# Cross-attention and routed FFN on eight cores: the last tile's logits from unnormalised tokens, unit products in TensorE's waits, and earlier spreading of queries

**Trace summary.** How to read it: one execution, slowest core, us unless ns; L and a number is a source line. 1 busy time by engine, 2 the same in 40 slices (tenths; PEclk the granted TensorE clock), 3 DMA queues, 4 the chain that set the end, 5 groups by cost and what they waited for, 6 DMA issues and landing times.

```text
span 160.0 us, 4063 instructions; the slowest of 8 cores (154.8 to 160.0 us)
## 1 busy us (share of the span) xinstructions
PE 137.8 (86%) x1676; PEld 90.3 (56%) x1676; DVE 84.8 (53%) x280; ACT 82.9 (52%) x139; POOL 10.2 (6%) x22
## 2 busy tenths in 40 slices
PE   0379678999599999999999999999989995969990
PEld 0255445665486766676767467666544543457760
DVE  1376611287615189258885147487238786568001
ACT  3002495667547388866757857474534618470000
POOL 6103000000000003000030000011000011000000
PEclk9999999999879999999999999999999998699998
DMA  3899973999995778899989500009999999200000
GB/s 46 232 281 395 319 288 87 291 295 297 341 318 226 241 264 269 210 308 312 376 215 332 219 4 2 0 4 289 320 298 328 308 335 408 85 0 4 0 4 25
DMA packets 7293, 34.30 MB, mean 214 GB/s; under 512 B 846, under 2 KB 3062, under 8 KB 5606
## 3 DMA queue, kind: packets, MB, share of 16 engines
q1 hardware_dynamic: 6838, 33.66, 65.7%
q10 hardware_dynamic: 432, 0.33, 0.8%
HBM read 33.93 MB, written 0.06 MB: 212 GB/s over the span
## 4 chain that ended last, share of the span: by engine, by line
PE 79%; ACT 7%; DMA 5%; issue 4%; DVE 3%; SPq 1%; ACTq 0%; DVEq 0%
PE PS L847 14%; PE PS L858 14%; PE PS L928 14%; PE PS L874 10%; PE PS L891 7%; PE PS L1104 7%; DMA ctx_tail<-in_ctx 5%; PE PS L900 5%; PE PS L967 2%; PE PS L913 1%; ACT p_sb L397 1%; PE PS L935 1%; ACT room_h L372 1%; PE PS L1010 1%; ACT room_k L378 1%
## 5 line engine op out<-in xcount | busy, mean ns | idle before, releaser
L397 ACT ACTIVATE p_sb<-PS,sc_bias,sc_scale 125x896 f32<-125x896 f32 (+1 forms) x24 | 26.3, 1097 | 19.6 <-PE PS L874 19.4
L618 DVE TENSOR_SCALAR p_sb<-p_sb 125x896 f32<-125x896 f32 (+1 forms) x24 | 15.0, 626 | 34.9 <-ACT p_sb L397 34.8
L847 PE MATMUL PS<-ctx_tail,wk_raw 128*128 128x376 f32 x64 | 26.0, 535 | 1.3 <-DMA ctx_tail<-in_ctx 0.9
L858 PE MATMUL PS<-wv_raw,ctx_tail 128*125 128x256 f32 (+1 forms) x96 | 26.1, 410 | 0.0
L928 PE MATMUL PS<-w_slots,ownT 128*64 128x384 f32 x112 | 22.0, 526 | 0.8 <-ACT room_q L431 0.5
L874 PE MATMUL PS<-q_bd,room_k 32*125 32x112 f32 (+1 forms) x384 | 17.7, 294 | 3.3 <-issue 1.9
L858 PEld LDWEIGHTS PS<-wv_raw,ctx_tail 128*125 128x125 f32 (+1 forms) x96 | 18.0, 200 | 4.3 <-issue 0.8
L372 ACT ACTIVATE room_h<-room_h 128x1124 f32<-128x1124 f32 x16 | 18.2, 1138 | 0.0
L847 PEld LDWEIGHTS PS<-ctx_tail,wk_raw 128*128 128x128 f32 x64 | 12.5, 207 | 8.1 <-issue 2.9
L874 PEld LDWEIGHTS PS<-q_bd,room_k 32*125 32x125 f32 (+1 forms) x384 | 13.3, 185 | 5.6 <-issue 2.3
L891 PEld LDWEIGHTS PS<-p_sb,room_v 125*32 125x32 f32 (+1 forms) x768 | 10.9, 109 | 9.7 <-issue 8.8
(11 more groups left out here) (134 smaller groups left out, 134.1 us busy)
## 6 DMA issues: line engine op xcount, KB each, us to landing
w_slots<-in_wgu SPq DMA_DIRECT2D x7, 1536.0 KB, 12.3
room_h<-in_ctx SPq DMA_DIRECT2D x8, 1124.0 KB, 8.8
w_slots<-in_wd SPq DMA_DIRECT2D x4, 1536.0 KB, 16.9
ctx_tail<-in_ctx SPq DMA_DIRECT2D x8, 376.0 KB, 8.3
room_h<-in_wgu SPq DMA_DIRECT2D x1, 1536.0 KB, 8.7
pack<-in_pack SPq DMA_DIRECT2D x1, 1424.5 KB, 17.2
x_sb<-in_x SPq DMA_DIRECT2D x1, 336.0 KB, 9.4
wqT<-in_wq ACTq DMA_DIRECT2D x1, 256.0 KB, 5.9
```

Source lines behind the costliest of these rows:

```text
L397: nc.scalar.activation(p_sb[0:r, n % 2].rearrange("p (g x) -> p g x", g=NG4), PS[0:r, S_BANK:S_BANK + GR, 0:KH * PAIR], ACT.Exp, bias=sc_b ...
L618: nc.vector.tensor_scalar(p, p, EXP_MIN, EXP_MAX, ALU.max, ALU.min).then_inc(s.p_ready, 1)
L847: ins = mm(PS[:, K_BANK[j], 0:TAIL], wk_raw[:, k, js], ctx_tail[:, w % TAILS, k, 0:TAIL], start=(k == 0), stop=(k == KH - 1))
L858: ins = mm(PS[0:rows[c], K_BANK[half], c % 2 * H:(c % 2 + 1) * H], ctx_tail[:, w % TAILS, k, keys], wv_raw[:, k], start=(k == 0), stop=(k ...
```

**Timings so far.**

- time, median of 3 runs: 161.89 us (159.6 to 162.27)
- profiled execution, its own time: 161.81 us
- its span, slowest core (core 2): 160.0 us
- spans of the eight cores: 156.2, 155.2, 160.0, 156.5, 155.9, 159.6, 159.2, 154.8 us
- their mean granted TensorE clock: 0.987, 0.995, 0.975, 0.989, 0.987, 0.976, 0.976, 0.994
- busy, core 2: PE 137.8 us (86%), DVE 84.8, ACT 82.9, POOL 10.2
- DMA: 34.30 MB, 214 GB/s over the span

**Reference program.**

```python
x = x + _L0_xattn_ref(_layernorm(x), ctx_2048, mask, ...)   # x (8, 56, 256), ctx (8, 1500, 256)
x = x + _L0_ffn_ref(_layernorm(x), ...)

# attention, 16 heads of 16; q from x, k and v from ctx
scores = clip(q @ k.T / sqrt(16), -50, 50); scores = where(attend, scores, -10000), clipped again
probs = softmax(scores); ctx = probs @ v
delta = rs * _nan_clean(ctx @ Wo.T + bo)
delta = (delta - mu) / sqrt(var + EPS_LN) * ln_gamma + ln_beta

# FFN: 64 experts in 8 groups, 4 groups kept, top 6 experts, at most CAP = 48 tokens per expert
router_logits = layernorm(x) @ gate_w
scores = sigmoid(router_logits); scores_b = scores + bias
# groups ranked by the sum of their two best scores_b, then top 6 in the kept groups
y = sum over picked experts of w * (silu(x @ w_gate[e]) * (x @ w_up[e])) @ w_down[e]
shared = silu(x @ ws_gate) * (x @ ws_up) @ ws_down
```

**Change tried.** The last tile's tokens are transposed as they are (`x1`), without the second normalisation. The gate's columns are centred once: a product with a matrix of 1/256 gives their means, and `gate_neg` is mean minus gate. The exponential of the last tile takes the reciprocal root as its scale, so exp(-logit) comes out as before. `token_second(last)` goes. On ScalarE the table load and the SiLU of job 6 move ahead of the hidden transposes' copies; one hidden transpose moves behind that of the tokens. `stay_awake` multiplies the unit matrix by itself, with a result nobody reads: ten times before the first transposes, twice and six times around the first queries, eight times before the position products. The queries of the later windows (second half) are saved before `attention_output(0)`, and those of window 2 are spread in chunk 0 instead of chunk 1 of window 1.

```diff
@@ gpsimd
             step(nc.gpsimd.memset(k_sb[:, :, :, TAIL:], 0.0))
+            step(nc.gpsimd.memset(mean_of[:], 1.0 / H))
             nc.gpsimd.memset(ownT[:], 0.0).then_inc(consts_ready, 1)
@@ scalar, exp_logits(t)
-                    nc.scalar.activation(neg[:], PS[0:TT, M_BANK, 0:E], ACT.Exp, scale=-1.0).then_inc(s.neg_ready, 1)
+                    if t < NT - 1:
+                        nc.scalar.activation(neg[:], PS[0:TT, M_BANK, 0:E], ACT.Exp, scale=-1.0).then_inc(s.neg_ready, 1)
+                    else:
+                        act.wait_ge(s.rstd_ready, (1 if general else 3) + 1 + 2 * t)
+                        nc.scalar.activation(neg[:], PS[0:TT, M_BANK, 0:E], ACT.Exp, scale=rstd[:, t:t + 1]).then_inc(s.neg_ready, 1)
@@ scalar, side(w, c): in "if c == 0"
+                        if not general and w == 1:
+                            act.wait_ge(q_clean, 3)
+                            queries_spread(slice(2, 3))
@@ scalar, side(w, c): in "if c == 1"
-                        if not general and w == 1:
-                            act.wait_ge(q_clean, 3)
-                            queries_spread(slice(2, 3))
@@ scalar, behind the loop
                 silu_late(5)
-                for j in range(FIRST):
-                    hidden_turned(j)
                 silu_late(6)
                 nc.scalar.activation(warm[:], ident[0:1, 0:1], ACT.Exp)
+                for j in range(FIRST - 1):
+                    hidden_turned(j)
                 tokens_turned(NT - 1)
+                hidden_turned(2)
                 hidden_turned(5)
@@ vector, token_first(t)
-                    step(nc.vector.scalar_tensor_tensor(out=x_new[:], ...))
+                    nc.vector.scalar_tensor_tensor(out=x_new[:], ...).then_inc(s.x1_ready, 1)
+                    dve.wait_ge(s.x1_ready, t + 1)
                     moments([x_new[:]], t)
@@ vector, side(w, c)
-                    if not general and w == 1 and c == 0:
-                        queries_saved(slice(1, 2), slice(TT, TOK), PS[:, M_BANK, 0:REST].unsqueeze(1), 3)
...
+                    if not general and w == 2 and c == 1:
+                        dve.wait_ge(mean_psum, 1)
+                        nc.vector.tensor_tensor(gate_neg[:], PS[:, M_BANK, 0:E].unsqueeze(1).to_broadcast([128, KH, E]), gate_sb,
+                                                ALU.subtract).then_inc(gate_ready, 1)
@@ vector, loop over the chunks
+                        if not general and w == 1 and c == 0:
+                            queries_saved(slice(1, 2), slice(TT, TOK), PS[:, M_BANK, 0:REST].unsqueeze(1), 3)
                         if u and t == 0 and c == 0:
                             attention_output(u - 1)
@@ vector, behind the loop
                 hidden_late(5)
-                token_second(last)
                 hidden_late(6)
@@ tensor
-                def turn_tokens(t):
-                    pe.wait_ge(s.xn2_ready, t + 1)
+                def turn_tokens(t, awake=0):
                     bank_next(s.xnT_ready, t + 1)
+                    stay_awake(awake, M_BANK)
+                    if t < NT - 1:
+                        pe.wait_ge(s.xn2_ready, t + 1)
+                    else:
+                        pe.wait_ge(s.x1_ready, t + 1)
+                    src = xn2 if t < NT - 1 else x1
                     for k in range(KH):
-                        ins = turn(PS[:, M_BANK, k * TT:(k + 1) * TT], xn2[:, k * 128:(k + 1) * 128], ident[0:TT, 0:TT])
+                        ins = turn(PS[:, M_BANK, k * TT:(k + 1) * TT], src[:, k * 128:(k + 1) * 128], ident[0:TT, 0:TT])
@@ tensor, logits(t)
+                    weights = gate_sb
+                    if t == NT - 1:
+                        pe.wait_ge(gate_ready, 1)
+                        weights = gate_neg
@@ tensor
+                def stay_awake(times, bank):
+                    for _ in range(times):
+                        mm(PS[:, bank, 0:128], ident[:], ident[:], start=True, stop=True)
                 if not general:
                     pe.wait_ge(ident_ready, 1)
+                    stay_awake(10, S_BANK)
                     pe.wait_ge(xh_ready, 1)
...
                     ins.then_inc(xT_psum, 1)
+                    stay_awake(2, S_BANK)
                     pe.wait_ge(xT_ready, 1)
...
                     ins.then_inc(q_psum, 1)
+                    stay_awake(6, S_BANK)
                 project_keys(0, 0)
@@ tensor, side(w, c): in "if c == 1"
+                        if not general and w == 2:
+                            bank_next(gate_ready, 1)
+                            for k in range(KH):
+                                ins = mm(PS[:, M_BANK, 0:E], mean_of[:], gate_sb[:, k], start=(k == 0), stop=(k == KH - 1))
+                            ins.then_inc(mean_psum, 1)
@@ tensor, behind the loop
-                for j in range(FIRST):
+                for j in range(FIRST - 1):
                     turn_hidden(j)
                 turn_tokens(last)
+                turn_hidden(2)
...
                 bank_next(s.weights_ready, 1)
+                stay_awake(8, M_BANK)
                 for t in range(NT):
```

More of the change, by code:

```diff
@@ L81, in __init__ @@
         self.ctx_ready = one("ctx_ready")
-        self.od_psum, self.od_saved, self.xn2_ready = one("od_psum"), one("od_saved"), one("xn2_ready")
+        self.od_psum, self.od_saved, self.x1_ready, self.xn2_ready = one("od_psum"), one("od_saved"), one("x1_ready"), one("xn2_ready")
         self.xnT_psum, self.xnT_ready = one("xnT_psum"), one("xnT_ready")
@@ L102, in build @@
         ident = sb("ident", [128, 128])
+        mean_of = sb("mean_of", [128, 128])
+        gate_neg = sb("gate_neg", [128, KH, E])
         ones = sb("ones", [KC, 32])
@@ L212, in build @@
         bo_psum, bo_ready = sem("bo_psum"), sem("bo_ready")
+        mean_psum, gate_ready = sem("mean_psum"), sem("gate_ready")
         main, redo = Signals(sem, ""), Signals(sem, "_g")
@@ L645, in token_first @@
                     dve.wait_ge(s.rstd_ready, base + 2 * t)
-                    step(nc.vector.scalar_tensor_tensor(out=x_new[:], in0=raw[:], scalar=rstd[:, t:t + 1], in1=x_sb[:, t],
-                                                        op0=ALU.mult, op1=ALU.add))
+                    nc.vector.scalar_tensor_tensor(out=x_new[:], in0=raw[:], scalar=rstd[:, t:t + 1], in1=x_sb[:, t],
+                                                   op0=ALU.mult, op1=ALU.add).then_inc(s.x1_ready, 1)
+                    dve.wait_ge(s.x1_ready, t + 1)
                     moments([x_new[:]], t)
@@ L911, in logits @@
                     bank_next(s.neg_ready, t + 1)
+                    weights = gate_sb
+                    if t == NT - 1:
+                        pe.wait_ge(gate_ready, 1)
+                        weights = gate_neg
                     for k in range(KH):
-                        ins = mm(PS[0:TT, M_BANK, 0:E], xnT[:, k], gate_sb[:, k], start=(k == 0), stop=(k == KH - 1))
+                        ins = mm(PS[0:TT, M_BANK, 0:E], xnT[:, k], weights[:, k], start=(k == 0), stop=(k == KH - 1))
                     ins.then_inc(s.logit_psum, 1)
```

**Outcome.** Run time went down by 3.2%.

The changed kernel takes 155.60 us (median of 4 runs, 155.38 to 156.40) against 161.56 us (median of 4, 159.60 to 162.27) before. That is 6.0 us less by the medians; the ratio of the runs is put at 0.968, with a 95% interval of 0.958 to 0.978.

The account below looks back on a forecast made before the run. TensorE was taken to bound the kernel, busy for 86% of the span. On the slowest core 2.0 + 0.75 + 1.5 - 0.3 + 1.7 = 5.65 us, less some for another core's clock loss, gave 156.8 us (153.8 to 159.8).

Parts of the forecast that it names:

- Start, 2.0 us: First key products: unit products keep TensorE at work, so the clock is up when the context lands; 2.0 us gained.
- The fear that the later unit products hold the keys back: At the start, the later unit products may delay the keys by a few tenths of a us.
- Third window, 0.75 us of waiting and 1.5 us of clock: Earlier queries nearly remove the 1.86 us wait ahead of its scores: net 0.75 us, and 1.5 us on cores that lost the clock.
- the new wait ahead of the weighted values: VectorE saves queries before finishing the first window's output, so about 0.9 us of new wait was expected there.
- The 0.3 us for the mean product and the centred gate: Cost of the added mean product and gate work, put at 0.3 us and subtracted from the gains.
- End, 1.7 us: Last tile: unnormalised tokens bring earlier logits and a held clock, less eight unit products and VectorE's queue; counted as 1.7 us.
- 1.6 us of earlier logits: At the end, second moments and root leave the path, so logits come about 1.6 us sooner.
- 1.5 us of clock and 1.8 us of added unit products: At the end: 1.5 us gained if the clock holds; about 1.8 us for eight unit products ahead of the position products.
- The way to the other side: No early clock rise, keys and positions delayed, late window output making a clock-halving gap: about 161.5 us, no faster than before.

**Why the prediction was right, and which terms were off.**

The forecast was 156.8 us (153.8 to 159.8 us), as a sum of three gains on the slowest core; measured were 155.6 us against 161.6 us before.

**Main cause.** The change takes 6.0 us off mainly because TensorE spends less time at the lower of its two clocks (1.2 instead of 2.4 GHz), and it does so on every core. Before, no core escaped the slow first keys, three of eight lost the clock in the third window and six of eight at the end; the three with both falls had spans of 159.2 to 160.0 us, and the slowest core is the metric. A core without either fall (core 7) had 154.8 us and has 152.7 us now, 2.1 us less; core 2, which had both, went from 160.0 to 153.1 us, 6.9 us less. The 4.8 us between these two gains are what the falls and the later rise of the clock at the start cost: 0.9 us more in the first keys, 1.9 us in the third window and 1.6 us at the end; of the 0.4 us left, 0.2 us is in when the first keys could start. Of the 6.9 us of core 2, waits that went away for good, less the added gate products, are only 1.1 - 0.3 = 0.8 us. Taken out one at a time, the parts cost 1.95 us (the unit products at the start, in which TensorE multiplies the unit matrix by itself), 2.25 us (the earlier saving and spreading of the queries) and 1.3 us (the whole end), 5.5 us together; each of the three can be off by about 0.7 us, by which the kernel before was slower when it ran beside these kernels than beside the changed one, and the 1.3 us is not clear of the spread of its runs.

**Start, 2.0 us: right.** The unit products were forecast to have the clock up when the context lands, and so they did, by the durations. From the first key product to the first scores core 2 took 7.10 us before and 4.42 us after; without the unit products at the start the kernel took 157.55 us. The eight records of the first key products went from 5.35 us to 2.76 us on core 2; over all profiles they took 2.69 to 2.77 us on the 32 cores with unit products ahead and 3.61 to 5.35 us on the 16 without. The granted clock in the profile does not show this, it is 1.00 in both; that the lower clock is the cause is an inference from products of the same shape that take twice the time. The fear that the later unit products hold the keys back did not come true on core 2, where the keys still waited 0.31 us for their transfer; on three other cores they followed the unit products at once, and a few tenths are not excluded there. Nor was the gain absorbed by the stretch behind, where ScalarE adds up the masked part of the context: from the first scores to the second transposes of the queries' tokens it is 7.04 us before and 7.03 us after on core 2, so it moved as a whole. The Trainium skill, "TensorE: Matmul & The Clock Gate", Part 1: The HAM clock gate, says that 1.2 GHz is the default and that activity releases the higher clock; by that rule the durations agree, with 4.97 us without and 2.76 us with unit products ahead for the same eight records, and the granted clock of the trace, 1.00 throughout the start, does not.

**Third window, 0.75 us of waiting and 1.5 us of clock: right in kind and nearly in size.** The stretch from the first scores to the third window's went from 25.20 to 24.09 us, 1.1 us of waiting saved instead of 0.75 us, since the new wait ahead of the weighted values was 0.65 us and not 0.9 us. The clock term was under-sized: behind the old gap of 1.86 us, scores and values took 4.39 us instead of 2.46 us, so 1.9 us and not 1.5 us. With the queries put back where they were, the gap of 1.85 us returned, the granted clock behind it was 0.61 over 4 us, and the kernel took 157.85 us. With the queries in their old place the clock fell here on 8 of 16 cores, over two kernels; with them moved on none of 32, over four. The 0.3 us for the mean product and the centred gate stand: from the third window's scores to the last output product core 7 went from 80.28 to 80.63 us, and with the gate as before, in the kernel whose end was put back, most cores read 80.28 or 80.29 us again.

**End, 1.7 us: the size was right, the reasons only half.** The 1.7 us was a judgement and not a sum: the terms named, 1.6 us of earlier logits, 1.5 us of clock and 1.8 us of added unit products, give 1.3 us, and less if VectorE holds the routing back. The logits did come 1.6 us sooner (from the new tokens to the logits 3.98 us before, 2.34 us after) and the clock held through the last gate and up products (2.80 us instead of 4.32 us). But the forecast set the two gains against the eight unit products as if they added up on every core. They do not: from the new tokens to the down products a core whose clock held took 12.70 us before and takes 12.77 us now; only those that had fallen, with 14.3 us, gained 1.6 us. The eight products take 1.95 us, start before VectorE has the last tile's picks and end 0.8 us behind them, with other position products and a transpose still to come; so the product that needs the picks starts 1.7 us after them, and the eight give back just what the unnormalised tokens bring. The step that missed is how these terms combine: the eight products were counted as a cost alone, and their other side, that they keep the clock up for the down products, stood nowhere. Without them the stretch was 11.1 to 11.2 us on all cores, some 1.6 us shorter, but on three of eight cores the clock fell in the down products, which cost them 1.1 to 1.7 us, and the kernel took 155.20 us, only 0.4 us less. They are an insurance that costs about as much as the loss. In the four kernels with unnormalised tokens the clock held through the last gate and up products on all 32 cores, in the two with normalised ones it fell on 9 of 16: that is what the end of the change bought (the new order on ScalarE came with the unnormalised tokens and was not tried apart).

**The remaining fall.** The way to the other side that the forecast named, the delayed output of the first window making a new gap that halves the clock, did not come about: the new wait was 0.65 us, and no core fell behind it. But one core lost its clock elsewhere. Core 3 after the change had the second window's key products in 2.81 us, where 1.53 us is usual, behind waits for ScalarE of 1.42 and 0.46 us that end at 20.8 and 22.6 us, and its way from the first scores to the third window was 25.77 us instead of 24.09 us. These waits are not new: every core has them, before and after. The same fall struck one core of eight in each of the four profiled kernels with the unit products at the start, also where the queries stood in their old place, and none of the 16 cores of the two kernels without them. So the moved queries are not its cause; whether the start products are, by shifting where a later fall can strike, or whether it is chance, was not tested. It cost that core 1.7 us, but the kernel nothing in that execution: core 4, which had no fall but the latest first keys (10.34 us, where core 3 had 9.36 us) and some tenths more further on (0.35 us from the third window's scores to the last output product, 0.4 us behind the start of the down products), has the same span of 153.8 us.

The sum on core 2, from these stretches: 2.7 (start) + 1.1 + 1.9 (third window) - 0.3 (gate) + 1.6 (end) = 7.0 us, against 6.9 us measured; the slowest core being another one after the change, 6.2 us are left of it between the spans of 160.0 and 153.8 us.

**What to carry to other kernels.**

Where the time is that of the slowest of many cores, compare the cores first: spans that fall into two groups with different granted clocks say that a short wait of TensorE costs more than itself on some cores, and closing that wait is worth the wait on all and the fall on the slowest. Unit products were free here where TensorE waited for a transfer anyway, and cost most of their length (1.65 of 1.95 us) where another engine's result arrived while they ran; put them there only if the clock behind would lose more. Compare the durations of equal products as well as the granted clock, which stood at 1.00 while the first keys took twice their time. A fall that strikes some cores has to be judged by the distribution over the cores, not by one core's trace.

**What the runs showed of the hardware.**

A wait of TensorE of under 2 us was enough for the lower clock, and not each time. Behind the same wait ahead of the token transposes (1.5 us, and 0.7 us more ahead of the logits) six cores of the kernel before took 4.3 to 4.5 us for the last gate and up products and two took 2.8 us. Behind a wait of 1.86 us in the third window three of eight cores fell. The granted clock of core 2 in three stretches of 2 us around the fall in the third window (42 to 48 us) was 0.73, 0.50 and 0.92, so 1.7 us of full speed went missing; a fall cost 1.6 to 1.9 us in the products behind it. With the tokens normalised as before and the two earlier parts of the change in, one core waited 1.64 us ahead of weighted values at 56.64 us and kept its clock, 1.000 over the run. Where TensorE had done little before them, the first keys differed too: 3.99 to 5.35 us before the change, by core (5.6 to 7.1 us from their start to the first scores), and 2.69 to 2.77 us on all eight after it (4.3 to 4.4 us), with unit products ahead. The Trainium skill, "TensorE: Matmul & The Clock Gate", Part 1: The HAM clock gate, says that the number of slow products at the start of one and the same kernel differs from run to run; no kernel was traced twice here, but between the cores of one run the trace shows such a spread, in the 3.99 to 5.35 us of the first keys.
